# A block of causal attention and experts on eight cores: the causal mask moved from TensorE's matmuls to VectorE's maximum and minimum, with a new order of work

## The chip, the cores and the metric

One Trainium2 chip, all 8 cores; each core computes a quarter of the query rows of one of the two batches. The metric is the device time of the slowest core in microseconds, as the median of several runs.

## The reference

```python
def attn(x, wq, wk, wv, wo):                     # x: (2, 1024, 512), 32 heads of 16
    q, k, v = (x @ w for w in (wq, wk, wv))      # rotary applied to q and k
    scores = einsum('bqhd,bkhd->bhqk', q, k) / sqrt(16)
    scores = where(tril(ones(s, s)), scores, finfo.min)
    probs = softmax(scores)
    return einsum('bhqk,bkhd->bqhd', probs, v).reshape(b, s, d) @ wo

def ffn(x, W_base, b_base, W_router, A_stack, B_stack):   # 8 experts of rank 16, top 2
    probs = softmax(x @ W_router.T); combine = normalised top 2 of probs
    h = einsum('nd,erd->ner', x, A_stack) * combine
    return x @ W_base.T + b_base + 2.0 * einsum('ner,eor->no', h, B_stack)

x = x + attn(layernorm(x), ...)
x = x + ffn(layernorm(x), ...)
```

## The kernel before

Every core normalises and projects all 1024 tokens of its batch (K and V) and computes 256 queries, every fourth token, so that each of the 8 blocks of 128 keys has 32 queries of its own. Projections are made in high and low float32r parts, three matmuls for one product (`three_products`, L963). K and Q come in four pieces `d` of 8 heads; a piece is copied by ScalarE (`read`, L646), rotated by VectorE (`swap` L787, `sine` L795, `add` L810) and by GpSimd or VectorE (`cosine`, L552 or L803), and stored and loaded again through DRAM in another layout (`low`, `load`, on SyncE's queue).

Attention then goes over 8 groups `g` of 4 heads:

- `M g i a`: 128 columns of queries (4 heads by 32 queries of block i) against the keys that they may see, in parts of up to 512 keys (L1015). The maxima have two banks. The last part of a block holds its own 128 keys; there a bfloat16 matmul of an identity with the mask adds -1e30 to the later keys (L1018).
- `reduce g i a`: VectorE takes the maximum of the bank (L818 for blocks of one part, L820 for those of two, L823 joins them). `rows g` is a TensorE transpose of the 8 columns of maxima (L1024), `round g` VectorE's copy of it (L831) and GpSimd's four small DMAs (L583) into the stacked queries, where the maximum is one more row of the contraction.
- `S g u`: scores of keys by queries, 11 units of up to 512 columns for a group (L1042), in three banks. For each block of keys in a unit a matmul of the mask with an identity adds -1e30 to the 32 own queries of each head (L1050).
- `exp g u`: ScalarE's exponential into one of two halves of `probs` (L690). `PV g b`: for each of four batches of two key blocks, probabilities times values (L1075). A half is overwritten only when its PV is done.
- `O`, `SEL`, `invert`, `divide`, `att high`, `att low`, `WO`: copy out (L699), selection of numerators and sums (L1090), reciprocal (L840), quotient (L845), and the output layer (L1102).

A tail for two tiles of 128 queries follows: `x1` (residual, L857), statistics, transposes, routing, base layer and expert layer, `y`.

The order is written out by hand: `PLAN` is one list of steps; each engine walks it and issues the steps that are its own, in that order, so the list sets each queue's order and semaphores alone hold the engines together. SyncE's queue has the stores and `load g`, GpSimd's the cosines, low parts and row copies.

Of the kernel before, what the change touches and what calls it, by code (L numbers as in the profile page):

```python
# [54 lines left out]
MASKED = -1e30  # L55
BATCHES = ((0, 1), (2, 3), (4, 5), (6, 7))
# [5 lines left out]
C_ID, C_MQ, C_MK, C_IQ = 0, P, 2 * P, 3 * P  # L62
C_SEL = C_IQ + GH * OWN
# [20 lines left out]
def make_units():  # L84
# [33 lines left out]
    W K 1; T_low 6; swap K 0 0; T_low 7; V 0 2; W_low V 3; Q 0 0 0; V 0 3; copy_V 0; cosine K 0 0; sine K 0 0; ones 0; W_low K 1;
    Q 0 0 1; Q 0 0 2; Q 0 0 3; K 0 1 0; K 0 1 1; read Q 0 0; add K 0 0; high K 0 0; low K 0 0; swap Q 0 0; cosine Q 0 0;
    sine Q 0 0; K 0 1 2; K 0 1 3; V 1 0; V 1 1; add Q 0 0; read K 0 1; high Q 0 0; W Q 1; masks; low Q 0 0; K 1 0 0; V 1 2; V 1 3;  # L120
    K 1 0 1; swap K 0 1; diagonal 0 0; cosine K 0 1; sine K 0 1; K 1 0 2; W_low Q 1; copy_V 1; diagonal 0 1; add K 0 1;
# [1109 lines left out]
```

## Time and profile before

| what | us |
|---|---|
| median of 3 runs (196.59 to 199.28) | 197.93 |
| the profiled execution, its own time | 197.05 |
| its span, slowest core (core 5) | 195.0 |
| spans of the 8 cores | 188.9 to 195.0 |
| TensorE busy | 172.2 |
| VectorE busy | 118.4 |
| ScalarE busy | 95.6 |
| GpSimd busy | 90.3 |

The span is from the first to the last instruction of a core; the execution's own time includes what lies around it. Matmuls are pipelined and the ends of their records are modelled, so the price of one is better read from the start of the next.

### The profile page before, as it was taken

What the parts mean: (1) busy time and instruction counts of PE and PEld (TensorE: products, weight loads), DVE (VectorE), ACT (ScalarE), POOL (GpSimd) and SP (SyncE); (2) the same over time, 40 slices, a digit from 0 to 9 for tenths busy, and PEclk for the clock granted to TensorE, in tenths of its full rate; (3) what the DMA queues carried; (4) which work ended last, traced back from release to release, by engine and by line L of the source; (5) the groups of instructions that cost most, each with busy time, mean ns of one, the idle gap of its engine ahead of it and who ended that gap; (6) DMA issues with size and microseconds to landing.
All of it is one profiled execution on the core that took longest, in us unless ns stands there. A gap on an engine that the chain in (4) does not pass through costs nothing.

```text
span 195.0 us, 3604 instructions; the slowest of 8 cores (188.9 to 195.0 us)
## 1 busy us (share of the span) xinstructions
PE 172.2 (88%) x1311; PEld 125.4 (64%) x1311; DVE 118.4 (61%) x252; ACT 95.6 (49%) x208; POOL 90.3 (46%) x110
## 2 busy tenths in 40 slices
PE   7338999999997999994979979979999999997893
PEld 2126888777775777763857757636676766875671
DVE  6499379798754532553948956927538631057763
ACT  2075754545508522642427584828696656541110
POOL 8576696456592900007637304009875094002330
PEclk9975799999999999999699999969999999998799
DMA  6899823234930294799546749995469900000002
GB/s 141 244 272 350 298 95 92 84 103 100 178 87 0 42 179 94 126 156 118 156 119 125 137 87 122 318 290 150 139 132 158 140 8 0 0 3 0 0 0 108
DMA packets 15776, 24.14 MB, mean 124 GB/s; under 512 B 3216, under 2 KB 8464, under 8 KB 15760
## 3 DMA queue, kind: packets, MB, share of 16 engines
q1 hardware_dynamic: 14736, 23.89, 53.6%
q0 software_dynamic: 1024, 0.04, 0.4%
q8 instruction: 10, 0.16, 0.4%
q14 instruction: 6, 0.05, 0.1%
HBM read 18.11 MB, written 5.77 MB: 122 GB/s over the span
## 4 chain that ended last, share of the span: by engine, by line
PE 76%; DVE 9%; issue 4%; DMA 4%; ACT 3%; POOL 2%; SPq 0%; DVEq 0%; ACTq 0%; POOLq 0%
PE ps L963 27%; PE ps L1015 12%; PE ps L1042 12%; PE ps L1075 10%; DMA v_all<-x 4%; PE ps L1102 3%; PE ps L1090 3%; PE ps L1050 3%; PE ps L1018 2%; DVE small L763 2%; PE ps L972 2%; ACT q_diag L670 1%; PE ps L1120 1%; DVE v_all L773 1%; DVE xT L778 1%
## 5 line engine op out<-in xcount | busy, mean ns | idle before, releaser
L690 ACT ACTIVATE probs<-ps 128x384 f32<-128x384 f32 (+3 forms) x88 | 42.9, 522 | 34.4 <-PE ps L1050 20.3
L820 DVE TENSOR_REDUCE max_parts<-ps 128x1 f32<-128x512 f32 x64 | 36.1, 584 | 18.9 <-PE ps L1015 9.2
L583 POOL DMA_DIRECT2D query_stack<-max_rows x32 | 16.8, 532 | 52.9 <-DVE max_rows L831 52.9
L963 PE MATMUL ps<-xT,w_hl 128*128 128x512 f32 (+1 forms) x144 | 35.9, 385 | 3.5 <-ACT rot L646 2.7
L1015 PE MATMUL ps<-k_high,q_diag 128*128 128x512 f32 (+2 forms) x96 | 35.5, 404 | 3.1 <-issue 2.7
L1042 PE MATMUL ps<-query_stack,key_stack 113*128 113x512 f32 (+7 forms) x128 | 35.5, 356 | 1.9 <-issue 1.9
L963 PEld LDWEIGHTS ps<-xT,w_hl 128*128 128x128 f32 x144 | 25.1, 203 | 6.8 <-issue 3.6
L963 PE MATMUL ps<-w_hl,xT 128*128 128x512 f32 x96 | 26.2, 402 | 0.0
L1042 PEld LDWEIGHTS ps<-query_stack,key_stack 113*128 113x128 f32 x128 | 22.8, 198 | 4.1 <-issue 2.9
L1015 PEld LDWEIGHTS ps<-k_high,q_diag 128*128 128x128 f32 x96 | 18.5, 195 | 9.4 <-issue 4.9
L1075 PE MATMUL ps<-probs,v_all 128*32 128x96 f32 (+7 forms) x512 | 21.7, 300 | 0.0
L818 DVE TENSOR_REDUCE neg_max<-ps 128x1 f32<-128x128 f32 (+3 forms) x32 | 14.9, 486 | 10.2 <-PE ps L1018 9.9
L1050 PE MATMUL ps<-ident_q,mask_k 128*128 128x64 bf16 (+1 forms) x96 | 19.3, 214 | 0.0
L963 PEld LDWEIGHTS ps<-w_hl,xT 128*128 128x128 f32 x96 | 17.2, 190 | 2.9
L840 DVE RECIPROCAL rec<-ps 128x128 f32<-128x128 f32 x8 | 7.5, 945 | 14.8 <-PE ps L1090 14.8
L1075 PEld LDWEIGHTS ps<-probs,v_all 128*32 128x32 f32 x512 | 12.5, 112 | 4.5 <-issue 0.6
L646 ACT COPY rot<-ps 128x512 f32<-128x512 f32 (+1 forms) x12 | 6.2, 517 | 18.3 <-PE ps L963 9.4
L1050 PEld LDWEIGHTS ps<-ident_q,mask_k 128*128 128x128 bf16 x96 | 8.8, 99 | 9.6 <-issue 5.2
L1018 PE MATMUL ps<-mask_q,ident_b 128*128 128x128 bf16 x64 | 14.8, 232 | 0.0
L552 POOL TENSOR_TENSOR rot<-rot,tables 128x512 f32<-128x512 f32 (+1 forms) x9 | 11.4, 1261 | 6.9 <-DVE swapped L787 6.8
L670 ACT ACTIVATE q_diag<-q_high,cst 128x256 fp32r<-128x256 f32 x32 | 14.5, 508 | 0.0
L972 PE MATMUL ps<-cst,v_all 128*128 128x128 f32 x32 | 7.2, 377 | 7.1 <-ACT v_all L633 4.4
(101 smaller groups left out, 244.1 us busy)
## 6 DMA issues: line engine op xcount, KB each, us to landing
key_stack<-k_parts SPq DMA_DIRECT2D x16, 256.0 KB, 5.4
v_all<-x SPq DMA_DIRECT2D x4, 512.0 KB, 8.0
k_parts<-k_high SPq DMA_DIRECT2D x8, 256.0 KB
k_parts<-low SPq DMA_DIRECT2D x8, 256.0 KB
key_stack<-k_parts SPq DMA_DIRECT2D x16, 128.0 KB, 5.8
probs<-wv SPq DMA_DIRECT2D x1, 1024.0 KB, 12.8
query_stack<-q_parts SPq DMA_DIRECT2D x16, 64.0 KB, 5.8
raw_end<-wo SPq DMA_DIRECT2D x1, 1024.0 KB, 8.4
```

The source lines that it names most:

```text
L552: nc.gpsimd.tensor_tensor(blocks(mine, kind), blocks(mine, kind), table(0, kind, c), ALU.mult).then_inc(cos_done, 1)
L583: nc.gpsimd.dma_start(dst.bitcast(F32), src.bitcast(F32)).then_inc(rows_loaded[s], 16)
L670: nc.scalar.activation(q_diag[:, g % 2, :, h], q_high[:, d % 2].bitcast(F32).rearrange("p (j t) -> p j t", j=NB), ACT.Copy, scale=head_of[ ...
L690: nc.scalar.activation(probs_of[b % 2][:, probs_at(u):probs_at(u) + cols], score_bank(g, u)[:, 0:cols], ACT.Exp, scale=SCALE).then_inc(exp ...
L818: nc.vector.tensor_reduce(neg_max[:, g, i:i + 1], src, AX.X, ALU.max, negate=True).then_inc(max_read, 1)
L820: nc.vector.tensor_reduce(max_parts[:, i - NB // 2, a:a + 1], src, AX.X, ALU.max).then_inc(max_read, 1)
L963: done = mm(out_ap, stationary(a), moving(b), start=first and p == 0, stop=last_of_group and p == 2)
L1015: last = mm(bank, q_diag[:, g % 2, i].rearrange("p h q -> p (h q)"), k_high[:, g // 2 % 2, a * CHUNK:a * CHUNK + n], start=True, stop=not ...
L1018: last = mm(bank[:, n - P:n], ident_b[:], mask_q[:], start=False, stop=True)
L1042: mm(bank[:, at:at + cols], key_stack[rows, s, pair, j * P:(j + 1) * P], query_stack[rows, s, pair, :, j * OWN:NQ], start=at == 0, stop=Fa ...
L1050: last = mm(bank[:, at:at + cols].rearrange("p (h q) -> p h q", h=heads)[:, :, 0:OWN], mask_k[:], ident_q[:, 0:heads], start=False, stop=j ...
L1075: last = mm(ps[2 * HD * h:2 * HD * (h + 1), O_BANK[g], j * OWN:NQ], v_all[:, j, g * GH + h], probs_of[b % 2][:, at:at + w], start=j == 0, ...
```

## The change

The mask matmuls on both the maxima (L1018) and the scores (L1050) are left out, and with them the bfloat16 copies of the mask and identities. VectorE adds the mask to the last part of a block in the same instruction that takes its maximum (`tensor_tensor_reduce`, add and max, with a mask tile whose last 128 columns hold the mask and the others zero). All partial maxima now go into `max_parts`, and one reduction makes all 8 columns. After the exponentials of a key block, VectorE takes the minimum of the block's own 128 probabilities (4 heads by 32 queries) and a tile `cap` that is 0 for later keys and 3e38 elsewhere (step `hide`); PV waits for it. The order of the steps is written anew.

```diff
-                if len(key_parts(i)) == 1:
-                    nc.vector.tensor_reduce(neg_max[:, g, i:i + 1], src, AX.X, ALU.max, negate=True).then_inc(max_read, 1)
+                if a == len(key_parts(i)) - 1:
+                    hidden = mask_q[:, CHUNK - key_parts(i)[a]:CHUNK]
+                    nc.vector.tensor_tensor_reduce(src, src, hidden, 1.0, LOWEST, op0=ALU.add, op1=ALU.max,
+                                                   accum_out=max_parts[:, i, a:a + 1]).then_inc(max_read, 1)
                 else:
-                    nc.vector.tensor_reduce(max_parts[:, i - NB // 2, a:a + 1], src, AX.X, ALU.max).then_inc(max_read, 1)
+                    nc.vector.tensor_reduce(max_parts[:, i, a:a + 1], src, AX.X, ALU.max).then_inc(max_read, 1)
...
+            def hide(g, j):
+
+                u = max(u for u in range(NU) if any(i == j for i, _ in UNITS[u][1]))
+                if (g, j) == (0, 0):
+                    dve.wait_ge(rest_of_consts, 16)
+                dve.wait_ge(exp_done, score_turn[g, u] + 1)
+                at, w = probs_column(j, 0), seen_by(j)
+                mine = probs_of[UNITS[u][0] % 2][:, at:at + GH * w].rearrange("p (h q) -> p h q", h=GH)[:, :, 0:OWN]
+                nc.vector.tensor_tensor(mine, mine, cap.unsqueeze(1).broadcast_to([P, GH, OWN]), ALU.min).then_inc(hidden_done, 1)
...
-                if diagonal:
-                    last = mm(bank[:, n - P:n], ident_b[:], mask_q[:], start=False, stop=True)
-                last.then_inc(max_filled, 1)
+                mm(bank, q_diag[:, g % 2, i].rearrange("p h q -> p (h q)"), k_high[:, g // 2 % 2, a * CHUNK:a * CHUNK + n],
+                   start=True, stop=True).then_inc(max_filled, 1)
...
-                blocks_here = sorted({j for j, _ in items})
-                for j in blocks_here:
-                    heads = 2 * sum(i == j for i, _ in items)
-                    cols = heads * seen_by(j)
-                    last = mm(bank[:, at:at + cols].rearrange("p (h q) -> p h q", h=heads)[:, :, 0:OWN], mask_k[:], ident_q[:, 0:heads],
-                              start=False, stop=j == blocks_here[-1], skip_group_check=True)
-                    at += cols
...
                 pe.wait_ge(exp_done, score_turn[g, mine[-1]] + 1)
+                pe.wait_ge(hidden_done, max(hidden_turn[g, j] for j in BATCHES[b]) + 1)
...
-    O 6 1 2; WO 3 0 1; x1 0; PV 7 3; stats3 0; rstd3 0; O 7 1 2; SEL 3 1 2; xn 0; XT 0; invert 3 1; divide 3 1 2; XT_high 0;
+    divide 3 0 1; PV 7 3; att_high 3 0 1; O 6 1 2; O 7 1 2; SEL 3 1 2; att_low 3 0 1; invert 3 1; divide 3 1 2; att_high 3 1 2;
```

GpSimd's queue around the row copies of group 2 before (L583: row copies; L552: cosine product; L560: low part; the first `x4` here belongs to group 2, and the product behind it is the cosine of K 2 0):

```order
L569 MEMSET v_all 128x128x16
L552 TENSOR_TENSOR rot<-rot,tables 128x256
L583 DMA query_stack<-max_rows 1x8x32 x4
L552 TENSOR_TENSOR rot<-rot,tables 128x512
L560 TENSOR_TENSOR low<-rot,q_high 128x256
L560 TENSOR_TENSOR low<-rot,k_high 128x512
```

and now (L590, L559 and L567 in the changed kernel):

```order
L576 MEMSET v_all 128x128x16
L567 TENSOR_TENSOR low<-rot,q_high 128x256
L559 TENSOR_TENSOR rot<-rot,tables 128x512
L590 DMA query_stack<-max_rows 1x8x32 x4
L567 TENSOR_TENSOR low<-rot,k_high 128x512
L559 TENSOR_TENSOR rot<-rot,tables 128x512
```

The cosine product of K 2 0 stands ahead of the row copies of group 2 instead of behind them.

VectorE's queue in the maxima of group 7 before, from the copy of group 6's rows on (L818 and L820: maxima; L840: reciprocal; L845: quotient):

```order
L831 CAST max_rows<-ps 8x128
L818 TENSOR_REDUCE neg_max<-ps 128x1
L840 RECIPROCAL rec<-ps 128x128
L818 TENSOR_REDUCE neg_max<-ps 128x1 x2
L820 TENSOR_REDUCE max_parts<-ps 128x1 x4
L840 RECIPROCAL rec<-ps 128x128
L820 TENSOR_REDUCE max_parts<-ps 128x1
L845 TENSOR_TENSOR att<-ps,rec 128x256
L820 TENSOR_REDUCE max_parts<-ps 128x1 x3
```

and the later half of the same maxima now (L826: masked maximum, in two instructions; L829: maximum; L905: `hide`; L849, L854: reciprocal, quotient):

```order
L826 ISA ps,max_parts<-ps,mask_q 128x256
L826 ISA max_parts 128x1
L849 RECIPROCAL rec<-ps 128x128
L905 TENSOR_TENSOR probs<-probs,cst 128x4x32 x3
L829 TENSOR_REDUCE max_parts<-ps 128x1
L905 TENSOR_TENSOR probs<-probs,cst 128x4x32
L826 ISA ps,max_parts<-ps,mask_q 128x384
L826 ISA max_parts 128x1
L854 TENSOR_TENSOR att<-ps,rec 128x256
L829 TENSOR_REDUCE max_parts<-ps 128x1
L826 ISA ps,max_parts<-ps,mask_q 128x512
L826 ISA max_parts 128x1
```

Each masked maximum is two instructions, and the clippings of group 5 stand between the maxima of group 7.

TensorE's queue at the end of attention before, from the last scores of group 7 on (L1042: scores; L1050: their masks; L1075: PV; L1102: output layer; L1090: selection; L1111: the tail's first transposes):

```order
L1042 MATMUL ps<-query_stack,key_stack 128x64 x2
L1050 MATMUL ps<-ident_q,mask_k 128x4x32
L1050 MATMUL ps<-ident_q,mask_k 128x128
L1075 MATMUL ps<-probs,v_all 32x64 x4
L1075 MATMUL ps<-probs,v_all 32x32 x4
L1075 MATMUL ps<-probs,v_all 32x128 x4
L1075 MATMUL ps<-probs,v_all 32x96 x4
L1102 MATMUL ps<-wo_hl,at_hl 128x512 x3
L1075 MATMUL ps<-probs,v_all 32x64 x4
L1075 MATMUL ps<-probs,v_all 32x32 x4
L1090 MATMUL ps<-out_raw,cst 128x128 x4
L1111 MATMUL ps<-cst,centred 128x128 x4
```

and now, from the second PV of that stretch on (L1083: PV; L1113: output layer; L1098: selection):

```order
L1083 MATMUL ps<-probs,v_all 32x64 x4
L1083 MATMUL ps<-probs,v_all 32x32 x4
L1113 MATMUL ps<-wo_hl,at_hl 128x512 x12
L1083 MATMUL ps<-probs,v_all 32x128 x4
L1083 MATMUL ps<-probs,v_all 32x96 x4
L1083 MATMUL ps<-probs,v_all 32x64 x4
L1083 MATMUL ps<-probs,v_all 32x32 x4
L1098 MATMUL ps<-out_raw,cst 128x128 x4
L1113 MATMUL ps<-wo_hl,at_hl 128x512 x12
L1122 MATMUL ps<-cst,centred 128x128 x4
```

The output layer's 24 matmuls now all stand behind the last scores, in two runs of 12.

## Rows read from the trace of the kernel before

**Rows 1.** The page's shares: busy us, share of the span, instructions.

```profile
PE 172.2 (88%) x1311; PEld 125.4 (64%) x1311; DVE 118.4 (61%) x252; ACT 95.6 (49%) x208; POOL 90.3 (46%) x110
```

**Rows 2.** Stretches: length, busy PE, PEld, DVE, ACT, POOL, then clock, DMA share, GB/s.

```profile
0.00:50.80 50.80, 42.07 (x192) 31.11 (x192) 38.28 (x74) 24.17 (x45) 33.28 (x41) 0.90 0.62 179
50.80:84.40 33.60, 32.45 (x240) 23.58 (x239) 17.29 (x38) 16.98 (x39) 12.58 (x15) 1.00 0.54 98
84.40:118.00 33.60, 28.75 (x255) 21.58 (x252) 22.18 (x46) 16.85 (x38) 14.35 (x17) 0.95 0.68 124
118.00:154.60 36.60, 34.26 (x359) 23.73 (x351) 23.36 (x46) 23.14 (x53) 18.11 (x22) 0.95 0.84 187
154.60:174.20 19.60, 19.60 (x226) 14.37 (x216) 4.02 (x8) 11.70 (x29) 7.32 (x9) 1.00 0.09 10
...
95.00:98.00 3.00, 3.00 (x15) 2.48 (x13) 2.66 (x6) 2.21 (x5) 1.48 (x2) 0.62 0.45 152
```

**Rows 3.** Timeline from 87 to 93 us, GpSimd's and TensorE's: start, length.

```profile
87.36 2.10 POOL L583 DMA_DIRECT2D query_stack<-max_rows  x4 [18.77 <-DVE max_rows L831]
89.47 1.27 POOL L552 TENSOR_TENSOR rot<-rot,tables 128x512 f32<-128x512 f32 x1
...
92.24 0.94 PE L963 MATMUL ps<-xT,w_hl 128*128 128x512 f32 x3 [2.67 <-ACT rot L646]
```

**Rows 4.** Masks by stretch: first those on scores (L1050), then on maxima (L1018).

```profile
50.80:84.40 33.60, 3.42 (x17) 1.58 (x17) 1.00 0.54 98
84.40:118.00 33.60, 4.27 (x21) 1.94 (x21) 0.95 0.68 124
118.00:154.60 36.60, 7.44 (x37) 3.41 (x37) 0.95 0.84 187
...
50.80:84.40 33.60, 4.27 (x19) 1.72 (x19) 1.00 0.54 98
84.40:118.00 33.60, 3.55 (x15) 1.49 (x15) 0.95 0.68 124
118.00:154.60 36.60, 4.83 (x21) 2.02 (x21) 0.95 0.84 187
```

**Rows 5.** Timeline of TensorE, packed matmuls without masks and with them.

```profile
33.67 1.07 PE L963 MATMUL ps<-w_hl,xT 128*128 128x512 f32 x4
34.57 2.88 PE L963 MATMUL ps<-xT,w_hl 128*128 128x512 f32 x12
...
153.16 0.48 PE L1042 MATMUL ps<-query_stack,key_stack 113*128 113x512 f32 x1
153.48 0.20 PE L1050 MATMUL ps<-ident_q,mask_k 128*128 128x64 bf16 x1
153.53 0.48 PE L1042 MATMUL ps<-query_stack,key_stack 113*128 113x512 f32 x1
```

**Rows 6.** VectorE: timeline rows, and the group of 512-column maxima (mean ns).

```profile
172.78 0.29 DVE L850 TENSOR_TENSOR at_hl<-att,at_hl 128x128 fp32r<-128x128 f32 x1 [0.53 <-ACT at_hl L729]
174.19 0.69 DVE L857 TENSOR_TENSOR x<-ps,x_own 128x512 f32<-128x512 f32 x1 [1.12 <-PE ps L1102]
...
183.80 0.16 DVE L882 RECIPROCAL small<-small 128x1 f32<-128x1 f32 x1
183.88 0.21 DVE L883 SCALAR_TENSOR_TENSOR small<-small 128x8 f32<-128x8 f32 x1
...
L820 DVE TENSOR_REDUCE max_parts<-ps 128x1 f32<-128x512 f32 x40 | 27.0, 684 | 13.2 <-PE ps L1015 9.2 <-PE ps L1018 3.4
```

**Rows 7.** Timeline of GpSimd and VectorE from 29.6 to 31.5 us.

```profile
29.61 1.29 POOL L560 TENSOR_TENSOR low<-rot,k_high 128x512 fp32r<-128x512 f32 x1 [0.23 <-ACT k_high L659]
29.64 1.55 DVE L803 TENSOR_TENSOR rot<-rot,tables 128x256 f32<-128x256 f32 x1
31.11 0.41 DVE L795 TENSOR_TENSOR swapped<-swapped,tables 128x256 f32<-128x256 f32 x1
```

**Rows 8.** Waits: who for whom, us in total, times, longest.

```profile
ACT probs L690 <- PE ps L1075: 13.9, 10, 3.1
```

More of the change, by code:

```diff
@@ L118 @@
[L118 to L121, printed above, removed]
@@ new lines @@
+    exp 0 1; exp 0 2; exp 0 3; Q 2 0 0; M 2 0 0; S 0 4; S 0 5; M 2 1 0; M 2 2 0; Q 2 0 1; Q 2 0 2; hide 0 0; reduce 2 0 0;
+    reduce 2 1 0; reduce 2 2 0; hide 0 1; S 0 6; Q 2 0 3; M 2 3 0; S 0 7; M 2 4 0; PV 0 0; rows 1; M 2 4 1; M 2 5 0; V 6 0;
+    M 2 5 1; V 6 1; V 6 2; V 6 3; M 2 6 0; diagonal 3 0; exp 0 4; copy_V 5; diagonal 3 1; exp 0 5; exp 0 6; exp 0 7; read Q 2 0;
+    diagonal 3 2; reduce 2 3 0; reduce 2 4 0; swap Q 2 0; cosine Q 2 0; reduce 2 4 1; round 1; low Q 1 0; ones 1; reduce 2 5 0;
@@ new lines @@
+    exp 1 3; exp 1 4; read K 2 0; diagonal 4 0; reduce 3 1 0; hide 1 0; hide 1 1; reduce 3 2 0; reduce 3 3 0; swap K 2 0; M 3 4 0;
+    rows 2; PV 1 0; M 3 4 1; K 2 1 0; K 2 1 1; K 2 1 2; S 1 5; M 3 5 0; low Q 2 0; load 2; load 3; cosine K 2 0; round 2;
+    reduce 3 4 0; sine K 2 0; add K 2 0; reduce 3 4 1; K 2 1 3; M 3 5 1; Q 3 0 0; S 1 6; M 3 6 0; Q 3 0 1; S 1 7; S 1 8; K 3 0 0;
+    high K 2 0; read K 2 1; exp 1 5; exp 1 6; exp 1 7; reduce 3 5 0; reduce 3 5 1; swap K 2 1; low K 2 0; cosine K 2 1; S 1 9;
@@ new lines @@
+    Q 3 0 2; K 3 0 1; S 1 10; K 3 0 2; hide 1 2; sine K 2 1; add K 2 1; reduce 3 6 0; hide 1 3; M 3 6 1; M 3 7 0; Q 3 0 3;
+    K 3 0 3; S 2 0; M 3 7 1; high K 2 1; diagonal 4 1; read Q 3 0; exp 1 8; diagonal 4 2; exp 1 9; diagonal 4 3; reduce 3 6 1;
+    reduce 3 7 0; hide 1 4; hide 1 5; swap Q 3 0; PV 1 1; PV 1 2; M 4 0 0; exp 1 10; exp 2 0; read K 3 0; low K 2 1; cosine Q 3 0;
+    reduce 3 7 1; sine Q 3 0; reduce 4 0 0; add Q 3 0; hide 1 6; hide 1 7; M 4 1 0; K 3 1 0; S 2 1; M 4 2 0; PV 1 3; rows 3;
@@ new lines @@
+    M 4 3 0; S 2 2; S 2 3; M 4 4 0; S 2 4; K 3 1 1; S 2 5; M 4 4 1; high Q 3 0; exp 2 1; diagonal 5 0; exp 2 2; O 1 0 2;
+    diagonal 5 1; diagonal 5 2; exp 2 3; reduce 4 1 0; load 4; end_weights; low Q 3 0; M 4 5 0; K 3 1 2; M 4 5 1; M 4 6 0;
+    K 3 1 3; S 2 6; reduce 4 2 0; swap K 3 0; cosine K 3 0; reduce 4 3 0; round 3; reduce 4 4 0; sine K 3 0; reduce 4 4 1;
+    reduce 4 5 0; hide 2 0; hide 2 1; reduce 4 5 1; reduce 4 6 0; add K 3 0; exp 2 4; diagonal 5 3; exp 2 5; read K 3 1; exp 2 6;
@@ L211, in preln_block @@
     score_turn = {s[1:]: k for k, s in enumerate(s for s in plan if s[0] == "S")}
+    hidden_turn = {s[1:]: k for k, s in enumerate(s for s in plan if s[0] == "hide")}
     value_turn = {s[1:]: k for k, s in enumerate(s for s in plan if s[0] == "PV")}
```

164 lines of the change are left out of this document (78 added, 86 removed).

## The prediction

> **What bounds the kernel now.** I read the page's shares first, then the span cut at five marks, and then single rows inside the cuts. The marks are the transposes of the maxima of groups 0, 2, 4 and 7 (50.8, 84.4, 118.0 and 154.6 us in) and the first residual (174.2). The page [rows 1] shows TensorE busy 88% of 195.0 us and VectorE 61%. The cuts [rows 2] show where: TensorE is busy 32.45 of 33.6 us, 28.75 of 33.6, 34.26 of 36.6, then 19.6 of 19.6. It sets the end from 50.8 to 174.2. The cut 84.4:118 is the one with holes. One of them is a wait of 2.67 us at 92.24 for ScalarE's read of a projection [rows 3]. What stands behind it is on GpSimd's queue: four row copies at 87.36 had waited 18.77 us for VectorE, and a cosine product queued behind them began only at 89.47. The granted clock was 0.62 from 95 to 98, soon after TensorE had stood still. VectorE in the same cuts is busy 17.29, 22.18, 23.36 and 4.02 us: half free at first, a third free from 118 to 154.6. There ScalarE has 23.14, and the DMA share is the fullest, 0.84.
>
> **What the removal takes from TensorE.** 8 mask matmuls on the maxima and 12 on the scores of each of 8 groups go, 64 and 96. The price of one is not its 0.2 us in a row, since matmuls overlap; I take start to start. A 512-column score matmul with a mask behind it starts at 153.16, the next of its kind at 153.53: 0.37 us [rows 5]. Without a mask, 4 products of 512 columns take from 33.67 to 34.57: 0.225 each. So a mask costs 0.14 us there. The floor is what it occupies alone: the next score matmul of those rows starts 0.04 us after the mask. The other 0.10 lies in the matmul behind it. I take 0.13, as most stand in packed pairs of this kind. The masks fall so [rows 4]: 36 in the first of the cuts (17 on scores and 19 on maxima), 36 (21 and 15), 58 (37 and 21); the rest are 10 before 50.8 and 21 after 154.6. By 0.13 that is 4.7, 4.7, 7.5, and 1.3 and 2.7 us, 20.9 in all (6.4 at the floor). TensorE's needs become 27.8, 24.1, 26.7 and, after 154.6, 16.9 us.
>
> **What it puts on VectorE.** Three things.
> First, 64 clippings of probabilities (`hide`), 128 floats a partition, both inputs in SBUF. The nearest row is the subtraction of 128 floats at 0.29 us [rows 6]. Where nothing is waited for, the next instruction starts before the last ends: 0.08 us after the start of one that takes 0.16, 0.08 early. So 0.21 a clipping, 13.4 us in all.
> Second, the 64 masked maxima: the order shows each as two instructions, the main one and one that writes a single column. The main one reads as many PSUM columns as the reduction did. An addition of 512 columns from PSUM and SBUF took 0.69 us, a reduction 0.684 [rows 6], so I take no difference, and 0.06 as the upper end for the column written back to PSUM, which no row shows. The one-column instruction is nearest to the reciprocal of one column: 0.16 us, the next one 0.08 behind its start. I take 0.08 (5.1 us in all), with 0 and 0.16 as ends.
> Third, waits between VectorE and GpSimd. Beside a GpSimd subtraction that began at 29.61 and took 1.29 us, VectorE's product of 256 columns took 1.55 us, where one at 31.11 took 0.41 [rows 7]. The clippings have two SBUF inputs as those do; the reductions do not. GpSimd is busy 45 us of the 103.8 between the first and fourth mark [rows 2], some 30 of them in computing. At a chance of a quarter and a mean rest of 0.6 us a clipping pays 0.15 us (ends 0 and 0.65).
> The Trainium skill (SBUF — State Buffer, section "SBUF: two separate sides") says that a VectorE instruction with two SBUF inputs and a GpSimd one that reads SBUF hold the shared ports in turn, each for its whole length. By that rule a clipping waits out any GpSimd product that it meets, and a GpSimd product a clipping; the row at 29.64 agrees, with 1.55 us.
> The casts of the constants become two fills and a cast, in a stretch of the first stage where TensorE has projections queued; nothing.
> So VectorE's sums: 50.8 to 84.4: 17.29 + 8 clippings (1.7) + 19 one-column ones (1.5) + port waits 1.2 = 21.7. 84.4 to 118: 22.18 + 18 clippings (3.8) + 15 (1.2) + 2.7 = 29.9. 118 to 154.6: 23.36 + 24 (5.0) + 21 (1.7) + 3.6 = 33.7. To 174.2: 4.02 + 14 (2.9) + 1 = 7.9.
>
> **Stage by stage.** The new plan shifts work a little between cuts; I leave it where it was.
> 50.8 to 84.4: TensorE 27.8 plus the idle 1.15 it had, plus 1.7 of new waits for a fuller VectorE, whose 21.7 is otherwise hidden: 30.6 instead of 33.6, **-3.0**.
> 84.4 to 118: TensorE 24.1, VectorE 29.9. The order shows the cosine product of K 2 0 now ahead of the row copies of group 2, so the wait of 2.67 us should go. VectorE is next and bounds the stage; with 0.9 of slack 30.8, **-2.8**.
> 118 to 154.6: TensorE 26.7, VectorE 33.7. VectorE bounds it. TensorE had 2.3 us of idle over its sum; I allow 1.7 over VectorE's: 35.4, **-1.2**.
> 154.6 to the end: the 21 masks give 2.7 us. Each PV batch now also waits for its clippings, and ScalarE already waits 13.9 us in 10 pieces for PV to free a half of the probabilities [rows 8]; the last two clippings (0.42) come into that loop, for the 8 batches of the last two groups 3.4 us at most, of which I take 2. The output products of d 0 and 1 (12 matmuls, 2.7 us) stand behind the last scores now, where before they filled holes: they keep TensorE busy while the last batches are made, and the first tile's residual stands behind both halves of the last selection: +0.9. The second tile's residual then follows at once, instead of some 5 us later: I take -1.2. Together **-1.0**, bounds -4 to +4.
> Up to 50.8 the order of weights and first maxima is new. TensorE is busy 42.07 of 50.8 us, its idle time being the wait for the first loads, which don't change; 10 masks are 1.3 us at most: **0**, bounds -1.5 to +1.5.
> Sum -8.0 against the profiled execution's 197.05 us: 189.1. The median of the runs stands 0.9 above that execution (197.93), so I forecast **190 us**.
>
> **Rivals.**
> (a) TensorE stays the bound and VectorE's load is covered. For it: VectorE was never full. Against it: 33.7 over 26.7 in the third cut. The gain is then the masks' 20.9 less what lay beside waits, some 16: **182 us**.
> (b) A wash: the loop of exponential, clipping, PV and next exponential closes at all 32 batches. At 0.42 us each 13.4 us go back; with cover for half, +7 on the forecast. The stacks of group 5 are also loaded later, behind the last weights, in the stage with the DMA share of 0.84. And a TensorE that stands still more often may see its clock fall, as after 92.24: **197 us**.
> (c) Slower: VectorE becomes the bound from 84.4 to 154.6 (70.2 us) by more than it gives. It had 45.5 there; 42 clippings and 36 masked maxima come on top, these at 0.22 each when nothing overlaps (7.9). It decides from (70.2 - 45.5 - 7.9) / 42 = 0.40 us a clipping, reached when most of them meet GpSimd. At 0.6 it is 78.6, +8.4; with half of the idle time that TensorE had beyond its sums there (7.2) added, and the other cuts' -4.0, that is 197.9 + 8.4 + 3.6 - 4.0: **206 us**.
> (d) It doesn't do what it says: the order shows no mask matmul left and the same columns in every maximum. I see no room for that.
>
> **How the numbers follow.** Forecast (186 to 194) 0.46; (a), below 186, 0.15; (b), 194 to 202, 0.23; (c), above 202, 0.16. Two per cent, about what a measurement of this kernel can tell from no change, is 194.0 to 201.9: faster 0.60, same 0.24, slower 0.16. The range leaves out the top of (c) and the bottom of (a): 183 to 203. The far ends of the unknown costs (masks at 0.04, one-column instructions at 0.16, port waits of 0.65) lead into (b) and (c).
>
> **What would show it.** Of the changed profile: TensorE busy about 20 us less, 152; VectorE 118 + 18 + port waits of some 9, 140 to 145. One-column instructions 0.08 start to start; clippings of 0.29 us with a few above 1. No wait of 2.7 us near 92. From 118 to 154.6 TensorE waits most for VectorE. From group 7's transpose to the end some 39 us. I am wrong if a clipping takes 0.5 us or more in the mean, if PV's wait for clippings is TensorE's largest in every stage, or if the first 50 us change by over 1.5.

## The result, and the profile after

The changed kernel took 210.31 us in the median (208.54 to 212.71), the kernel before on the same chip 198.61. The ratio is 1.058, 95% interval 1.042 to 1.074: **slower**, where I forecast 190 us and a range up to 203. The profiled execution of the changed kernel took 208.54 us, its slowest core spans 206.4. In some executions the cores of one die run some per cent longer at a lower clock; ratios here leave those out, and a kernel without an interval had too few others.

The page after, where [rows 1] showed TensorE 88% and VectorE 61%: shares, then the granted clock in 40 slices, then the chain that ended last by engine (TensorE had 76% of that chain before).

```profile
PE 167.0 (81%) x1151; PEld 121.4 (59%) x1151; DVE 143.5 (70%) x379; ACT 95.3 (46%) x208; POOL 90.4 (44%) x110
...
PEclk9855899899996699999999699757599997999999
...
PE 47%; DVE 26%; issue 9%; DMA 9%; ACT 4%; POOL 4%; DVEq 0%; ACTq 0%; POOLq 0%
```

VectorE's 143.5 us lie inside the 140 to 145 that I had worked out. TensorE was to fall to 152 and has 167.0: its matmuls are fewer, but fewer microseconds went with them than I had taken, and it ran longer at half clock. Its span cut at the transposes of the maxima of groups 0, 1, 2, 4, 6 and 7, in the columns of [rows 2]:

```profile
0.00:52.30 52.30, 42.35 (x181) 31.66 (x182) 39.11 (x81) 24.44 (x46) 33.19 (x41) 0.85 0.63 175
52.30:74.50 22.20, 15.36 (x79) 11.62 (x78) 10.43 (x36) 9.53 (x22) 7.30 (x8) 0.85 0.59 93
74.50:88.80 14.30, 14.30 (x114) 11.59 (x111) 8.48 (x32) 6.17 (x14) 6.00 (x8) 1.00 0.44 82
88.80:117.60 28.80, 25.57 (x211) 18.62 (x209) 24.46 (x72) 14.76 (x34) 13.86 (x16) 0.95 0.86 172
117.60:150.70 33.10, 24.03 (x182) 15.81 (x179) 25.68 (x61) 17.70 (x40) 12.93 (x15) 0.79 0.73 154
150.70:162.90 12.20, 11.81 (x119) 7.85 (x117) 10.15 (x33) 8.46 (x19) 4.58 (x6) 1.00 0.51 82
162.90:206.40 43.50, 33.55 (x279) 24.26 (x279) 25.20 (x68) 14.25 (x37) 12.56 (x16) 0.96 0.04 13
```

Two stretches hold most of the loss (the last, 43.5 us, has some 4 of it), 52.3 to 74.5 (TensorE busy 15.36 of 22.2 us, clock 0.85) and 117.6 to 150.7 (24.03 of 33.1, clock 0.79). In them are three stalls. TensorE's timeline: start, length, and in brackets how long it had stood and for whom.

```profile
66.30 1.19 PE L1057 MATMUL ps<-query_stack,key_stack 113*128 113x512 f32 x2 [6.38 <-issue]
...
132.75 0.77 PE L1057 MATMUL ps<-query_stack,key_stack 113*128 113x512 f32 x1 [4.52 <-issue]
...
143.96 1.85 PE L1033 MATMUL ps<-k_high,q_diag 128*128 128x256 f32 x3 [4.19 <-DVE max_parts L826]
```

The first two are the first scores of groups 0 and 4, which need the four row copies of their group. For group 0 the copies landed late. The view of transfers, from 50 us on, gives the median time from issue to landing of group 0's row copies, after and before:

```profile
query_stack<-max_rows POOLq DMA_DIRECT2D x4, 1.0 KB, 10.6
```

```profile
query_stack<-max_rows POOLq DMA_DIRECT2D x4, 1.0 KB, 4.5
```

What is new around them is on SyncE's queue after: load 1 is issued right behind load 0 (its first row is the one at 50.72), the row copies on GpSimd's queue only from 53.32 on. Before, load 1 stood behind the second store of K's low part and was issued from 66.3.

```profile
50.05 0.42 SPq L500 DMA_DIRECT2D query_stack<-q_parts  x1
50.72 0.30 SPq L498 DMA_DIRECT2D key_stack<-k_parts  x1
...
53.87 0.42 SPq L500 DMA_DIRECT2D query_stack<-q_parts  x1
```

Load 5 is issued from 123.89 on, behind the end weights, together with group 4's row copies (123.56); before it stood ahead of the end weights, at 114.15. I took that for the same thing again (T1 below), but group 4's copies did not take longer to land: 5.5 us in the median against 7.0 before. They were issued late. VectorE's copy of the maxima, `round 4`, stands behind six partial maxima that follow the transpose in the new order, where two did before. It began 5.4 us after the transpose at 117.6, and 0.3 after the one at 118.0 before:

```profile
122.99 0.27 DVE L840 CAST max_rows<-ps 8x128 fp32r<-8x128 f32 x1
```

```profile
118.29 0.28 DVE L831 CAST max_rows<-ps 8x128 fp32r<-8x128 f32 x1
```

The third stall is VectorE's. Its timeline around 138.5, and GpSimd's:

```profile
138.51 5.12 DVE L905 TENSOR_TENSOR probs<-probs,cst 128x128 f32<-128x128 f32 x1
143.56 0.29 DVE L826 CUSTOM_DVE_ANT_0 ps<-ps,mask_q 128x128 f32<-128x128 f32 x1
...
138.54 3.72 POOL L608 TENSOR_TENSOR wo_hl<-raw_end,wo_hl 128x512 fp32r<-128x512 f32 x3
142.22 1.25 POOL L608 TENSOR_TENSOR wb_hl<-raw_end,wb_hl 128x512 fp32r<-128x512 f32 x1
```

One clipping of 128 floats lasted 5.12 us, as long as four GpSimd subtractions without a gap (the low parts of the end weights). All 64 (min, median, max in ns, of the clippings' line):

```profile
L905 DVE TENSOR_TENSOR probs<-probs,cst x64: 227/290/5119, 69.5 to 181.6; 128x128 f32<-128x128 f32 x64
```

### The profile page after: what moved, and what is told of

It reads as the page before. It is cut to its first block, busy times and chain, and to the rows that moved or that the text cites. A ratio compares the mean times of both kernels' runs of the same rounds, so it can differ in the third digit from the quotient of the medians.

```text
span 206.4 us, 3429 instructions; the slowest of 8 cores (200.3 to 206.4 us)
## 1 busy us (share of the span) xinstructions
PE 167.0 (81%) x1151; PEld 121.4 (59%) x1151; DVE 143.5 (70%) x379; ACT 95.3 (46%) x208; POOL 90.4 (44%) x110
## 4 chain that ended last, share of the span: by engine, by line
PE 47%; DVE 26%; issue 9%; DMA 9%; ACT 4%; POOL 4%; DVEq 0%; ACTq 0%; POOLq 0%
PE ps L983 15%; PE ps L1083 8%; PE ps L1057 8%; PE ps L1033 7%; DMA query_stack<-max_rows 7%; DVE probs L905 5%; DVE ps L826 4%; PE ps L1098 3%; DMA v_all<-x 3%; PE ps L1113 2%; PE ps L992 2%; DVE small L770 2%; DVE swapped L794 2%; DVE rec L849 2%; DVE rot L810 2%
## 5 line engine op out<-in xcount | busy, mean ns | idle before, releaser
L1057 PE MATMUL ps<-query_stack,key_stack 113*128 113x512 f32 (+7 forms) x128 | 33.9, 356 | 14.0 <-issue 10.9
L1033 PE MATMUL ps<-k_high,q_diag 128*128 128x512 f32 (+2 forms) x96 | 35.5, 412 | 6.9 <-DVE max_parts L826 5.3
L826 DVE CUSTOM_DVE_ANT_0 ps<-ps,mask_q 128x128 f32<-128x128 f32 (+1 forms) x64 | 31.3, 497 | 12.8 <-PE ps L1033 12.3
L905 DVE TENSOR_TENSOR probs<-probs,cst 128x128 f32<-128x128 f32 x64 | 26.4, 440 | 17.5 <-ACT probs L697 17.0
L1057 PEld LDWEIGHTS ps<-query_stack,key_stack 113*128 113x128 f32 x128 | 22.3, 205 | 20.9 <-issue 16.4
L590 POOL DMA_DIRECT2D query_stack<-max_rows x32 | 16.9, 534 | 34.0 <-DVE max_rows L840 28.3
L1033 PEld LDWEIGHTS ps<-k_high,q_diag 128*128 128x128 f32 x96 | 19.2, 206 | 17.1 <-DVE max_parts L826 10.6
L829 DVE TENSOR_REDUCE max_parts<-ps 128x1 f32<-128x512 f32 x32 | 21.9, 683 | 10.1 <-PE ps L1033 10.1
L1083 PE MATMUL ps<-probs,v_all 128*32 128x96 f32 (+7 forms) x512 | 24.6, 323 | 2.3 <-DVE probs L905 1.7
L559 POOL TENSOR_TENSOR rot<-rot,tables 128x512 f32<-128x512 f32 (+1 forms) x9 | 10.7, 1191 | 30.0 <-DVE swapped L794 29.9
L1083 PEld LDWEIGHTS ps<-probs,v_all 128*32 128x32 f32 x512 | 13.8, 120 | 12.2 <-issue 5.8
L677 ACT ACTIVATE q_diag<-q_high,cst 128x256 fp32r<-128x256 f32 x32 | 15.3, 511 | 0.1
L567 POOL TENSOR_TENSOR low<-rot,k_high 128x512 fp32r<-128x512 f32 x8 | 10.3, 1300 | 11.3 <-ACT k_high L666 11.3
L992 PEld LDWEIGHTS ps<-cst,v_all 128*128 128x128 f32 x32 | 5.8, 210 | 9.0 <-issue 4.7
L552 POOL TENSOR_TENSOR w_hl<-v_all,w_hl 128x512 fp32r<-128x512 f32 x8 | 10.8, 1363 | 0.4 <-ACT w_hl L633 0.4
L802 DVE TENSOR_TENSOR swapped<-swapped,tables 128x512 f32<-128x512 f32 (+1 forms) x12 | 10.2, 850 | 0.2
## 6 DMA issues: line engine op xcount, KB each, us to landing
probs<-wv SPq DMA_DIRECT2D x1, 1024.0 KB, 11.7
```

The costliest lines, as they stand in the source:

```text
L552: nc.gpsimd.tensor_tensor(low_of, raw, high.bitcast(F32), ALU.subtract).then_inc(weight_low, 1)
L590: nc.gpsimd.dma_start(dst.bitcast(F32), src.bitcast(F32)).then_inc(rows_loaded[s], 16)
L677: nc.scalar.activation(q_diag[:, g % 2, :, h], q_high[:, d % 2].bitcast(F32).rearrange("p (j t) -> p j t", j=NB), ACT.Copy, scale=head_of[ ...
L826: nc.vector.tensor_tensor_reduce(src, src, hidden, 1.0, LOWEST, op0=ALU.add, op1=ALU.max, accum_out=max_parts[:, i, a:a + 1]).then_inc(max ...
L829: nc.vector.tensor_reduce(max_parts[:, i, a:a + 1], src, AX.X, ALU.max).then_inc(max_read, 1)
L905: nc.vector.tensor_tensor(mine, mine, cap.unsqueeze(1).broadcast_to([P, GH, OWN]), ALU.min).then_inc(hidden_done, 1)
```

## The experiments

Theories, before the first run: **T1**, the new order's placement of transfers (load 1, load 5, end weights) makes the stalls of 6.4 and 4.5 us and the half clock behind them. **T2**, clippings that meet GpSimd's products wait for them. **T3**, VectorE's added work as such, my rival (c). Ratios are to the kernel before, measured beside it.

The middle columns are a summary worked out from the traces: us between the transposes of the maxima of the named groups, median of the eight cores (2-5 is the sum of its three groups' medians); the last is the time at half clock from the transpose of group 0 to the end of the span, likewise.

| kernel | ratio (95%) | 0-1 | 1-2 | 2-5 | 5-6 | 6-7 | 7-end | half |
|---|---|---|---|---|---|---|---|---|
| before | 1 | 10.2 | 23.2 | 43.2 | 11.7 | 12.1 | 39.8 | 3.5 |
| after | 1.058 (1.042-1.074) | 21.2 | 14.3 | 38.2 | 22.3 | 12.2 | 43.5 | 27.3 |
| order_alone | 1.06, one run | 23.4 | 16.3 | 41.6 | 20.5 | 13.2 | 41.8 | 27.5 |
| work_in_old_order | 1.211 (1.200-1.222) | 9.1 | 29.2 | 60.6 | 22.5 | 21.4 | 40.4 | 71.5 |
| clippings_late | 1.106 (1.100-1.111) | 9.3 | 25.6 | 47.8 | 17.1 | 14.9 | 45.8 | 27.3 |
| no_clipping_old_order | 0.980 (0.971-0.989) | 9.3 | 22.1 | 42.0 | 11.5 | 11.4 | 38.8 | 7.5 |
| maxima_half | 0.991 (0.986-0.995) | 9.5 | 22.1 | 42.1 | 11.4 | 11.8 | 39.8 | 5.6 |
| one_operand | 1.018 (1.006-1.031) | 20.9 | 14.3 | 39.3 | 16.2 | 12.2 | 41.4 | 20.6 |
| low_weights_on_vector | 1.052 (1.046-1.057) | 21.4 | 14.3 | 39.5 | 19.2 | 15.3 | 41.5 | 29.8 |
| loads_moved | 1.029 (1.024-1.035) | 14.0 | 14.3 | 45.0 | 20.0 | 12.2 | 43.3 | 27.4 |
| loads_and_casts_moved | 1.030 (1.020-1.040) | 14.0 | 14.3 | 38.1 | 21.3 | 12.2 | 42.3 | 20.5 |
| both_repairs | 1.016 (1.011-1.022) | 14.0 | 14.3 | 37.8 | 17.3 | 13.7 | 42.3 | 20.7 |
| repairs_one_operand | 1.00, two runs | 14.0 | 14.3 | 38.3 | 17.0 | 15.3 | 40.7 | 18.4 |
| end_weights_late | 1.004 (0.992-1.016) | 14.0 | 14.3 | 37.6 | 11.8 | 20.4 | 41.8 | 15.1 |
| load6_first | 1.003 (0.998-1.007) | 14.0 | 14.3 | 37.9 | 11.8 | 19.6 | 42.5 | 16.2 |
| casts_last | 1.006 (1.002-1.011) | 14.0 | 14.3 | 37.9 | 11.8 | 12.2 | 50.5 | 19.3 |

The row copies of groups 0 and 4, also worked out from the traces: us from the transpose to the first copy's issue, and to the last copy's landing; and the median time from issue to landing of a copy (medians of the cores).

| kernel | 0: issued | 0: all landed | 0: one copy | 4: issued | 4: all landed | 4: one copy |
|---|---|---|---|---|---|---|
| before | 1.2 | 8.1 | 4.4 | 0.9 | 8.3 | 5.9 |
| after | 1.0 | 12.5 | 8.8 | 6.1 | 14.5 | 4.1 |
| order_alone | 1.0 | 12.7 | 9.3 | 6.3 | 15.2 | 6.7 |
| loads_moved | 1.0 | 6.7 | 3.4 | 6.1 | 13.2 | 5.1 |
| both_repairs | 1.0 | 6.7 | 3.4 | 6.1 | 13.6 | 5.5 |
| end_weights_late | 1.0 | 6.8 | 3.5 | 6.1 | 10.3 | 1.6 |

### The order, and the work, apart

order_alone: the plan text of the changed kernel without its 64 `hide` steps, the functions of the kernel before, and one semaphore more that this order needs.

> The kernel before, with its mask matmuls and its VectorE work, in the order of the changed kernel (the clippings struck out of it, the one wait that the order needs added). Theory T1 (the new order puts transfers badly: load 1 right behind load 0, load 5 behind the end weights, so that the row copies of groups 0 and 4 land late and TensorE stands still 6.4 and 4.5 us, then runs at half clock): 206 to 212 us, with a stall of 5 us or more at the first scores of group 0 and 3 us or more at those of group 4. Theory T2 (the clippings that meet products of GpSimd are the cost): within 2% of 198.6 us, since there are no clippings. Theory T3 (VectorE's added work as such): also within 2% of 198.6.

It took 209.40 us at its fastest, against 197.24. T1 had the total: with no clipping at all the order loses what the whole change loses. Group 0's stall is there (4.37 us at 65.55 on core 1, and 3.1 to 5.9 on the others, where T1 wanted 5 or more), and group 4's on seven of the cores (2.0 to 4.4). The new order is not worse everywhere: groups 2 to 5 are 1.6 us quicker with the same work.

work_in_old_order: the plan of the kernel before, each clipping put in.

```diff
-    exp 0 1; copy_V 5; ...; exp 0 3; Q 2 0 3; ...
+    exp 0 1; hide 0 0; copy_V 5; ...; exp 0 3; hide 0 1; Q 2 0 3; ...
```

> The changed kernel's work (no mask matmuls, clippings, masked maxima) in the order of the kernel before, each clipping right behind the last exponential of its key block. T1: the gain that was forecast appears, 188 to 195 us, and TensorE's two stalls of 6.4 and 4.5 us at the scores of groups 0 and 4 are gone (under 2.5 us each). T2: 200 to 210 us, since the clippings still meet the products of GpSimd; some last over 1 us and TensorE waits behind them. T3: 203 to 212 us, VectorE late throughout.

1.211, a miss of every number. The two stalls at the scores of groups 0 and 4 are gone as T1 said, but VectorE stands at the clippings for their exponentials and the maxima queue behind. One clipping there lasted 7.6 us on every core. The waits (who for whom, us in all, times, longest):

```profile
DVE probs L902 <- ACT probs L694: 36.7, 25, 3.9
...
PE ps L1030 <- DVE max_parts L823: 17.9, 10, 6.6
```

clippings_late (`hide g 2b; hide g 2b+1` right ahead of `PV g b`, same old order):

> The changed kernel's work in the order of the kernel before, both clippings of a batch right ahead of its weighted sum in the order instead of right behind the exponentials. If VectorE standing for exponentials was the cause of 1.211: VectorE's idle time before the clippings (36.7 us there) falls under 20 us and the ratio to 1.05 to 1.12. If the two-operand reads are the cause: ratio above 1.15 and the clippings' mean stays above 500 ns.

1.106, VectorE's wait for exponentials 11.5 us: about half of the loss went with that placement. Now TensorE waits for the clippings themselves:

```profile
PE ps L1080 <- DVE probs L902: 12.0, 7, 5.3
```

no_clipping_old_order (no `hide` step, and the wait for it at PV left out; so later keys keep their probabilities, which the computation must not have):

> The changed kernel's matmuls (none for masks) and its masked maxima in the order of the kernel before, with no clippings at all: the later keys' probabilities inside a core's own blocks stay as they are, nothing else is left out. It prices the removal by itself. If the mask matmuls lay on TensorE's path at 0.13 us each as I priced them (and the masked maxima fit): ratio to the kernel before 0.94 to 0.97. If the removal is given back on another engine or by the clock: 0.98 to 1.02. If the loss of the clippings in the old order (1.21) came from VectorE standing at each clipping for its exponential while reductions wait behind it, this kernel loses all of that; if it came from the masked maxima, it stays above 1.1.

0.980. The masked maxima are cheap and the whole difference from 1.211 is the clippings. It also prices the masks. Core 3 in the three of its four stretches that had full clock in both kernels (from the transposes of groups 0 to 2, 4 to 7, and 7 to the end), columns of [rows 2]; first the kernel before, then this one:

```profile
50.00:83.30 33.30, 32.32 (x238) 23.56 (x237) 17.24 (x38) 16.95 (x39) 12.55 (x15) 1.00 0.53 96
...
115.80:149.20 33.40, 32.79 (x365) 23.19 (x353) 23.41 (x46) 23.26 (x53) 18.09 (x22) 1.00 0.87 205
149.20:188.90 39.70, 33.06 (x287) 24.05 (x283) 17.28 (x50) 14.39 (x37) 11.96 (x15) 1.00 0.06 16
```

```profile
51.00:82.10 31.10, 29.32 (x204) 22.23 (x203) 18.17 (x58) 16.08 (x37) 12.57 (x15) 1.00 0.51 98
...
113.80:146.20 32.40, 29.82 (x303) 20.36 (x293) 24.09 (x68) 23.15 (x53) 18.09 (x22) 1.00 0.89 201
146.20:185.40 39.20, 31.27 (x274) 23.02 (x262) 17.29 (x50) 14.50 (x37) 11.93 (x15) 1.00 0.14 27
```

TensorE's busy time falls by 7.76 us for the 115 masks there (36, 58 and 21): 0.067 us each, not 0.13. In a packed pair the 0.13 holds: from a score matmul of 512 columns to the next of 448 it is 0.355 us with a mask between (before) and 0.233 without (this kernel), medians over the cores. But elsewhere the time came back: from a maximum's matmul of 384 columns to the next of 512 it is 0.318 us with the mask and 0.382 without. What TensorE waits for there is not shown. And of the 2.97 us taken between groups 4 and 7 only 1.0 reaches the span, since TensorE's idle time there rises from 0.61 to 2.58.

maxima_half: the kernel before with one half of the change.

```diff
-                if diagonal:
-                    last = mm(bank[:, n - P:n], ident_b[:], mask_q[:], start=False, stop=True)
+                    nc.vector.tensor_tensor_reduce(src, src, hidden, 1.0, LOWEST, op0=ALU.add, op1=ALU.max,
+                                                   accum_out=max_parts[:, i, a:a + 1]).then_inc(max_read, 1)
```

> The kernel before, order and all, with half of the change: the maxima's 64 mask matmuls leave TensorE and VectorE's maximum adds the mask (no instruction more on VectorE's path than the accumulator reads); the masks of the scores stay matmuls and there are no clippings. The whole computation is done. The removal of all masks without clippings gave 0.980 [0.971, 0.989]; if the maxima's share of it (64 of 160, at the larger free size) is proportional: 0.985 to 0.995. If the masked maximum costs VectorE time that TensorE waits for: 1.00 to 1.02.

0.991, interval below 1: the only kernel that does the whole computation and is faster than the kernel before, by about 1%.

### The ports

one_operand:

```diff
-  nc.vector.tensor_tensor(mine, mine, cap..., ALU.min).then_inc(hidden_done, 1)
+  nc.vector.tensor_reduce(scratch[:, k:k + GH], mine, AX.X, ALU.min).then_inc(hidden_done, 1)
```

> The changed kernel with each clipping replaced by a VectorE reduction that reads the same 512 probabilities per partition and one SBUF operand alone, and writes four numbers to a column of its own; the later keys' probabilities are left as they are. T2 (the two-operand clipping waits for GpSimd's products, one after another): no such instruction above 0.8 us, VectorE 8 to 10 us less busy, the 4.2 us stall at 143.96 gone, 203 to 207 us. T1 and T3: within 1.5 us of the changed kernel, and the long ones stay long if they are not from the ports.

1.018 against 1.058, more than T2's number. (Like the other kernels with this reduction it leaves the later keys' probabilities in.) The median of the instruction is the same, the tail is gone; and GpSimd had the same three subtractions in a row (first row: min, median, max ns; then VectorE's row and GpSimd's at that moment):

```profile
L907 DVE TENSOR_REDUCE scratch<-probs x64: 226/281/288, 67.0 to 171.2; 128x4 f32<-128x128 f32 x64
...
136.42 0.28 DVE L907 TENSOR_REDUCE scratch<-probs 128x4 f32<-128x128 f32 x1
...
136.44 3.76 POOL L609 TENSOR_TENSOR wo_hl<-raw_end,wo_hl 128x512 fp32r<-128x512 f32 x3
```

low_weights_on_vector gives these ten subtractions (`WT low`) to VectorE instead: `nc.gpsimd.tensor_tensor(low_of, ...)` becomes `nc.vector`, at the same step.

> The changed kernel with the ten subtractions that make the end weights' low parts taken from GpSimd (1.25 us each) and given to VectorE (some 0.69 us each, about 7 us in all), at the same places of the order. T2: the clipping of 5.12 us and that of 2.03 us are gone, VectorE's busy time stays about the same (+7 -8), TensorE's wait of 4.2 us is gone, ratio 1.03 to 1.045 against 1.058. T3 (VectorE's load as such): 7 us more work makes it slower, 1.06 to 1.09.

The longest clipping is 768 ns (median 286; up to 1360 on other cores), and VectorE, with 10 subtractions more, is 2.8 us less busy (140.7). T3, which wanted it slower, falls. But T2's 1.03 to 1.045 is missed too, as the time moves by 0.006 alone: stages 6 to 7 and 5 to 6 were 15.3 and 19.2 us.

```profile
L901 DVE TENSOR_TENSOR probs<-probs,cst x64: 221/286/768, 69.1 to 179.0; 128x128 f32<-128x128 f32 x64
```

### The transfers, one after another

loads_moved, on SyncE's queue:

```diff
- ...; load 1; W_low Q 3; low K 1 1; ...; load 4; end_weights; low Q 3 0; ...; load 5; low K 3 0
+ ...; W_low Q 3; low K 1 1; load 1; ...; load 4; low Q 3 0; load 5; end_weights; ...; low K 3 0
```

> The changed kernel with three steps moved on SyncE's queue alone: load 1 behind the store of low K 1 1, low Q 3 0 and load 5 ahead of the end weights. T1: both stalls gone; they are 6.4 + 4.5 us, and half clock of some 7 us behind each gives back up to 3 us more: 196 to 200 us. T2: the clippings' long waits stay, 202 to 207 us (only part of the transfers' stall is won). T3: 205 to 210 us.

Group 0 to 1 fell from 21.2 to 14.0 us, and its row copies landed in 3.4 us. T1's 196 to 200 us was missed all the same (203.0 at the fastest). Group 4's copies gained only 1.3 us by load 5's move (all landed at 13.2 against 14.5), for they were issued as late as before. And a new stall stands at 124: ScalarE's first cast of an end weight waited for its transfer, with exponentials behind it. ScalarE's row, then TensorE's:

```profile
123.17 0.62 ACT L728 CAST wo_hl<-raw_end 128x512 fp32r<-128x512 f32 x1 [9.03 <-DMA raw_end<-wo]
...
124.29 1.45 PE L1054 MATMUL ps<-query_stack,key_stack 113*128 113x384 f32 x3 [6.43 <-ACT probs L694]
```

loads_and_casts_moved puts `WT 0` to `WT 3` behind `exp 3 8` to `exp 3 10`:

> The kernel with the three transfers moved, and with ScalarE's first four casts of the end weights (WT 0 to 3) put behind the last exponentials of group 3, since after the move of the transfers the first cast stood 9.03 us for its weight with exponentials behind it, and TensorE 6.43 us behind those. T1 (placement of transfers and of what waits for them): that stall gone too, ratio 1.00 to 1.015, against 1.029. T2: the wait of 4 us behind a long clipping stays at the second group of casts. If the time stays at 1.03, transfers are not what matters.

2 to 5 is back at 38.1 us, and the ratio doesn't move (1.030): the clipping of 5.12 us is there as before, and 5 to 6 takes 21.3. So both repairs at once:

> Transfers and casts moved and the low parts of the end weights on VectorE, together. If T1 and T2 are the two causes and add up: ratio 0.97 to 1.00, faster than the kernel before at the low end. If they overlap: 1.00 to 1.02. T3: 1.02 or more.

1.016. The longest clipping is 1351 ns, yet group 4's scores still stand 3.98 us on core 7 for row copies that were issued 6.1 us after their transpose and took 6.6 us to land:

```profile
126.50 0.77 PE L1054 MATMUL ps<-query_stack,key_stack 113*128 113x512 f32 x1 [3.98 <-issue]
```

repairs_one_operand is that kernel with the reduction of one_operand:

> Both repairs, and each clipping replaced by the reduction that reads one SBUF operand and writes to a column of its own (the later keys' probabilities stay). What is left of the port's cost shows here: if the waits for GpSimd (cosines and rotation's low parts) still matter, 0.97 to 0.99 against 1.016; if the new order's other stalls hold the time, 1.00 to 1.015.

At its two fastest it took 194.87 and 196.60 us, and the kernel before 194.90 to 197.07: the ports are worth 1 to 2% more there, and the order still doesn't win. maxima_half_new_order (maxima_half's functions in loads_and_casts_moved's plan):

> The half change (masked maxima on VectorE, scores' masks on TensorE, no clippings) in the changed kernel's order with transfers and casts moved. The new order's groups 2 to 5 took 38.2 us between the transposes of the maxima against 43.2 before; if that is the order's merit and not the removed masks', this is the fastest: 0.965 to 0.985. If it is the removed masks' merit, 0.99 to 1.02.

1.023 (1.016 to 1.029), with no clipping in it, where the same functions in the order before gave 0.991: the rest of the loss is the order's. end_weights_late moves `end_weights` behind `low K 3 1`, and the casts and subtractions into groups 4 to 7; end_weights_late_half does it to the half change (low parts on GpSimd again), end_weights_late_one_operand to the reductions.

> The whole change with both repairs, and the end weights late as well. If the transfers are the rest of the loss: ratio 0.975 to 1.00 against 1.016; group 5 to 6 from 17.3 us to 13 or less. If the clippings are: 1.01 to 1.02.

> The half change (masked maxima on VectorE, scores' masks on TensorE) in the new order with transfers moved, and now also the end weights issued behind the last store of K (low K 3 1) and their casts and subtractions put in groups 4 to 7. If the row copies of group 4 landing behind the end weights are the rest of the loss: no wait over 2 us near 124 us, half clock after the start under 10 us (22.8 there), ratio 0.97 to 0.99 against 1.023. If not: 1.01 or more.

> The same with each clipping replaced by the reduction of one SBUF operand (the later keys' probabilities stay): what the ports still cost is its distance to the kernel above. From repairs_one_operand against both_repairs (about 1.006 to 1.016): 0.5 to 1.5% faster than the kernel above.

1.004 (0.992 to 1.016), 1.029 (1.014 to 1.043) and 1.008 (1.003 to 1.012). Group 5 to 6 fell to 11.8 us as foreseen: group 4's copies, issued as late as ever, landed in 1.6 us, and no stall of over 1.5 us is left at its scores. But 6 to 7 rose to 20.4: load 6 stood behind the end weights. The ports cost nothing measurable here any more. SyncE's queue, then TensorE:

```profile
121.20 1.40 SPq L509 DMA_DIRECT2D raw_end<-wo  x1
...
126.11 6.28 SPq L513 DMA_DIRECT2D raw_end<-b_stack  x1
...
137.55 0.32 SPq L495 DMA_DIRECT2D key_stack<-k_parts  x1
...
150.99 0.80 PE L1054 MATMUL ps<-query_stack,key_stack 113*128 113x512 f32 x1 [4.12 <-DMA query_stack<-q_parts]
```

load6_first puts `load 6` ahead of `end_weights` and the casts behind the exponentials of group 5, load6_first_half is its half change, casts_last puts the casts among the exponentials of groups 6 and 7.

> The whole change, all the computation, with both repairs; on SyncE's queue load 6 right behind the last store of K, then the end weights, then load 7; the casts of the end weights behind the exponentials of group 5 and their subtractions in the last maxima. If the loss of the new order is all transfers: stages 5 to 6 and 6 to 7 at 12 and 13 us, ratio 0.96 to 0.985. If the stall moves once more (load 7, or the casts late for the output projection): 1.00 to 1.02.

> The half change (masked maxima on VectorE, scores' masks on TensorE) in the same order. If the masks' removal is worth its 0.13 us each, this stands 1 to 4% above the kernel of this call with the whole change; if VectorE's clippings take back what the scores' masks give, the two are equal or this is the faster.

> The whole change as in load6_first, with the ten casts of the end weights behind the last exponential of group 5 and those of groups 6 and 7, and their subtractions behind the clippings of groups 6 and 7. If the stall of 4.36 us and the half clock behind it were all that is left: stage 6 to 7 at 12 to 14 us against 19.6, ratio 0.965 to 0.985. If the casts now delay the last exponentials or the output projection: 0.99 to 1.01, with the part after the last transpose above 43 us.

1.003, 1.018 (1.009 to 1.027) and 1.006. Each time the stall moved on: to a cast that waits for its weight, with TensorE behind the exponentials after it (first fence, load6_first), then to the scores of group 7, for load 7 stands behind the end weights (casts_last, second fence).

```profile
138.66 0.62 ACT L724 CAST wo_hl<-raw_end 128x512 fp32r<-128x512 f32 x1 [4.30 <-DMA raw_end<-wo]
...
139.72 0.64 PE L1054 MATMUL ps<-query_stack,key_stack 113*128 113x320 f32 x1 [4.36 <-ACT probs L690]
```

```profile
132.47 7.12 SPq L513 DMA_DIRECT2D raw_end<-b_stack  x1
...
157.54 1.59 PE L1054 MATMUL ps<-query_stack,key_stack 113*128 113x512 f32 x3 [7.74 <-DMA query_stack<-q_parts]
```

The end weights and what goes with them hold SyncE's queue for 12 to 16 us wherever they stand (110.2 to 122.4 after; 121.2 to 137.5 in end_weights_late), about as long as a group of the new order takes (10 to 16). In the kernel before they stand behind load 5, and no stall of over 2 us follows them; without masks and clippings in that order one core of eight had 3.13 us there. Group 4's stall has two parts, the late `round 4` and copies that take 4 to 7 us to land beside other transfers. Taking the end weights away from them (1.6 us) removed it; `round 4` alone was moved in no run, so what its place costs by itself is not shown. Nor was the end weights' transfer put on another queue, nor the clippings tried in the order before without their port waits. All three stay open. That half clock is a cost of its own is not shown apart from the stalls either: no run took one without the other.

## Why the prediction was wrong

- **"I leave it where it was" failed most.** I took the new plan as a small shift of work, at no cost, and followed it on GpSimd's and VectorE's queues, where the wait of 2.67 us near 92 did go. My -3.0 for the first two groups became +2.1 (35.5 us against 33.4), and -1.2 for the next to last stretch became +11.5 (groups 4 to 7: 45.0 against 33.4, medians of the cores). order_alone shows that the order by itself does both. For group 0 the row that decided is on SyncE's queue: load 1 ahead of K's second low store, and row copies that land in 8.8 us instead of 4.4 (loads_moved: 3.4, stall gone). For group 4 it is `round 4` on VectorE's queue, 5 us later, beside the end weights' transfers; there my T1 was wrong as well, for it blamed load 5. I had named load 5 behind the last weights, in rival (b), and priced it at nothing of its own.
- **The mask price of 0.13 us failed** over whole stretches, though packed pairs bear it. It gave 20.9 us; TensorE's busy time fell by 0.067 us a mask in no_clipping_old_order, nearer my floor of 0.04. That alone would not have missed: in my sum VectorE bounds the two middle stages, so only -3.0 shrinks to -0.7 and the end's -1.0 turns to +0.3, and -8.0 becomes -4.4 (some 194 us). Even with no clippings the whole gain was 2%.
- **Port waits.** The total was right by luck: 0.15 us a clipping is 9.6 us, and the clippings above 0.33 us on core 7 cost 9.8 us more than 0.29 each (7.6 to 10.0 on the others). But I had a quarter of them wait 0.6 us, and 7 of 64 waited, 1.4 us in the mean. Half of it comes in one piece of 5.12 us, and TensorE then stood 4.19. The Trainium skill (SBUF — State Buffer, section "SBUF: two separate sides") has the ports locked by one instruction for its whole length, and the other engine's blocked until that one ends. The trace agrees on the kind of instruction (two SBUF inputs wait, one_operand's don't) but not on how long: a clipping stood through four subtractions that followed each other without a gap.
- **VectorE's total was right** (143.5 us in 140 to 145), but not its shares: 24.5 us from group 2 to 4 and 35.8 from 4 to 7, where I had 29.9 and 33.7: work moved between the cuts here too. It bounded neither stage as I had it (busy 24.46 of 28.8 us and 35.83 of 45.3), and from 117.6 to 162.9 TensorE stood as long for row copies (4.5 us) as for VectorE (4.4). So rival (c) is wrong although its 206 us is the nearest number: its mechanism was a VectorE full by its load, from 0.40 us a clipping. The mean was 0.44, but a load of 10 subtractions more, which took the port waits away, made the kernel no slower.
- **Groups 2 to 4** were to give 2.8 us and gave 5.9 (27.7 against 33.6, sums of medians). order_alone gives 3.3 of it with the masks in place (30.3), so more than half is the order's, which I had not priced.
- **Up to 50.8** I had 0, bounds 1.5: measured +1.1. **After the last transpose** I had -1.0, bounds -4 and +4: measured +3.7, just within them (43.5 us, where I had some 39); one_operand gives 2.1 of it back.
- **The clock** I had as a side remark in (b). From group 0's transpose on it went from 3.5 to 27.3 us at half of 2.4 GHz; the long stretches begin within some us of a stall, and last on while TensorE is busy again.

## What to carry to other kernels

Where an order written as a table changes, compare every queue of it: a group of loads that moves ahead of a small late copy costs that copy's landing (8.8 us for 4.4 here), and a small copy that moves behind other work on its engine costs that wait (6.1 us for 0.9), with all behind it. Price a removed instruction by what a whole full-clock stretch loses, not by the spacing of two packed rows. Before an instruction with two SBUF inputs is put on VectorE's path, look for GpSimd instructions that stand in a row; the costly wait here was behind the longest run of them.

## What the hardware showed that I had not expected

- A VectorE instruction with two SBUF inputs that takes 0.29 us otherwise took 5.12 us beside four GpSimd subtractions without a gap (3.72 + 1.25 us); one with one SBUF input took 0.28 us at the same place (136.42 in one_operand).
- Four copies of 1 KB took 10.6 us to land (median of the four) beside a load's eight transfers, 4.5 us without.
- `b_stack`'s one transfer held SyncE's queue 3.46 us in the changed kernel, 5.32 in the kernel before, 6.28 and 7.12 in others. Why it varies is not shown.
- The maximum with the mask added in cost VectorE what the plain one did (0.70 and 0.69 us at 512 columns), its one-column read 0.14 us, overlapped.
